# Routing tokens to expert tiles inside the last attention, in place of computing every expert for every token

## What was changed

The block of the expert stage is gone; its work is appended to the second attention's block, whose loops over panels are unrolled.

- While panel w of the second attention is computed, panel w-1 is normalised, panel w-2 transposed and gated, and panel w-3 ranked: products with a triangle of ones count the tokens ahead of each for its two experts, and so give its two rows in the table `xs` in DRAM. GpSimd sends the rows there by indirect DMA, 8 of them for a panel, 128 rows each. The last feature is dropped (normalised features sum to zero, so its weights are taken from the others) and its place holds a constant, whose weights are the biases `b1` and `bg`.
- Panels 0 to 4 form part 0 (48 tiles of 128 rows at most), panels 5 to 7 part 1 (32 tiles). Each of the 80 tiles has one expert; a table made on VectorE tells which, and TensorE and SyncE load addresses from it into registers. Four tiles make a group: 20 groups, the last 8 of part 1.
- Each group's results go back by 4 indirect DMAs to the rows `2 * token + choice` of `ys`; the two rows of a token are then loaded and added to it with their weights.

Core of the diff (`stage_sem` in place of `sem`, index arithmetic and buffers left out):

```diff
+        def send(pool, v):
...
+            pool.wait_ge(placed, v + 1)
+            pool.wait_ge(part_low, v + 1)
+            for n in range(2 * SUB):
+                nc.gpsimd.indirect_dma_start(
+                    out=xs[:, :], out_offset=bass.IndirectOffsetOnAxis(ap=slots[:, v, n:n + 1], axis=0),
+                    in_=xrow[:, v % ROWS_KEPT, n % SUB, :], in_offset=None).then_inc(sent[v % ROWS_KEPT], 16)
...
+                def begin_panel(w):
+                    if w >= 3:
+                        pe.wait_ge(acc_out, 4 * w + 2)
+                        ranks(pe, w - 3, lambda a, b: PS[:, 3, a:b])
+                    pe.wait_ge(acc_out, 4 * w + 1)
+                    pe.wait_ge(const_low, 1)
+                    turn_panel(pe, w - 2, 0)
...
+            def after_masks(dve, w, j):
+                if j == 1 and w >= 3:
+                    place(dve, w - 3)
+                elif j == 2 and w >= 2:
+                    choose(dve, w - 2)
+                elif j == 3:
+                    finish(dve, w - 1)
+                elif j == 4:
+                    dve.wait_ge(summed_used, w + 1)
+                    panel_stats(dve, w - 1)
+                    panel_moments(dve, w - 1)
+                elif j == 5:
+                    panel_root(dve, w - 1)
+                    if w >= 2:
+                        count(dve, w - 2)
...
+            def sync(sp):
...
+                def results(part):
+                    sp.wait_ge(y_sent[part], 16 * PART_TILES[part])
+                    whole = ys[0:2 * N, :].rearrange("(p c n) f -> p c (n f)", p=P, c=PANELS)
+                    for c in PART_PANELS[part]:
+                        sp.dma_start(yk[c // SUB][:, c % SUB], whole[:, c, :]).then_inc(y_back[c], 16)
...
+                load_rows(1)
+                results(0)
+                results(1)
+                store(sp, 1)
...
+            def gpsimd(pool):
+                def give_back(g):
+                    pool.wait_ge(ids_ready, g + 1)
+                    pool.wait_ge(y_in, g + 1)
                     for s in range(SUB):
+                        nc.gpsimd.indirect_dma_start(
+                            out=ys[:, :], out_offset=bass.IndirectOffsetOnAxis(ap=row_to[:, SUB * g + s:SUB * g + s + 1],
+                                                                               axis=0),
+                            in_=y_rows(g)[:, s, :], in_offset=None).then_inc(y_sent[part_of(g)], 16)
+
+                send(pool, FIRST)
+                for g in range(SLOT_GROUPS):
+                    if g in (2, 4):
+                        send(pool, FIRST + g // 2)
+                    give_back(g)
...
+                def hidden(g):
+                    at_col = at_cols[g]
+                    pe.wait_ge(T_in, g + 1)
+                    for b in range(HB):
+                        if g >= 2:
+                            pe.wait_ge(h_low, HB * (g - 2) + b + 1)
+                        bank = 1 + 2 * (g % 2) + b
+                        for s in range(SUB):
+                            for n, (x_part, w_part) in enumerate(PARTS):
+                                last = nc.tensor.matmul(PS[:, bank, s * P:s * P + P],
+                                                        W1_p[:, w_part, bass.ds(at_col[s] + b * P, P)],
+                                                        xT[g % 2][:, x_part, s * P:s * P + P],
+                                                        start=(n == 0), stop=(n == len(PARTS) - 1))
+                        last.then_inc(h_done, 1)
...
+                pe.wait_ge(weights_low, 2)
+                for g in range(SLOT_GROUPS):
...
+                    hidden(g)
+                    if g + 1 < SLOT_GROUPS:
+                        turn_rows(pe, g + 1)
+                    if g == 0:
+                        columns_of(1)
+                    else:
+                        down(g - 1, g + 1)
```

More of the change, by code:

```diff
@@ L58 @@
 BIG = 2.0 ** 100
-SX, SW, SH, SB = 4.0, 64.0, 16.0, 64.0
+SX, SW = 2.0, 16.0
+SH = SX * SW
+HOT = 16.0
+PARTS = ((0, 0), (0, 1), (1, 0))
+ROW = 2 * F + 2
+LAST_F = F - 1
+FIRST = PANELS - 3
+PART_PANELS = (range(FIRST), range(FIRST, PANELS))
+PART_TOKENS = tuple(len(r) * PW for r in PART_PANELS)
+PART_TILES = tuple(2 * len(r) * SUB + E for r in PART_PANELS)
+PART_ROWS = tuple(E * (n + P) + E * P for n in PART_TOKENS)
+PART_BASE = (0, PART_ROWS[0])
+TILE_BASE = (0, PART_TILES[0])
+SLOT_TILES = sum(PART_TILES)
+ROWS_KEPT = 3
+SLOT_GROUPS = SLOT_TILES // SUB
+GROUPS_FIRST = PART_TILES[0] // SUB
+@dataclass
+class Experts:
+    sync: Callable
+    gpsimd: Callable
+    tensor: Callable
+    scalar: Callable
+    vector: Callable
+    turned: Callable
+    first_rows: Callable
 def gnn_moe_kernel(nc, x, adj, W0, a0, Wf, bf, W1, a1, Wg, bg, gbias, We1, be1, We2, be2, out):
@@ L81, in sem, with stage_sem @@
             return ctx.enter_context(nc.semaphore(name))
+        def stage_sem(name):
+            handle = ctx2.enter_context(nc.semaphore(name))
+            assert handle not in spent, name
+            of_stage.append(handle)
+            return handle
         passed = {str(e.engine): sem(f"passed_{n}")
@@ L245, in normalise, with flat, linker, link @@
                                            ALU.subtract, ALU.mult)
+        def flat(buf):
+            return buf.rearrange("p a b -> p (a b)")
+        def linker(eng, semaphore):
+            n = [0]
+            def link(ins):
+                n[0] += 1
+                ins.then_inc(semaphore, 1)
+                eng.wait_ge(semaphore, n[0])
+            return link
+        def clear_spent(pool):
+            for handle in spent:
+                pool.sem_clear(handle)
+        Wg_in = take_raw([E])
@@ new lines, in gnn_moe_kernel @@
+        gate_row = take_raw([E])
+        gate_bias = take_raw([E])
+        b2_rows = take_raw([F])
+        b2_p = take_raw([F], F16, 2)
+        Wg_p = [take_raw([E], F16, 2) for _ in range(2)]
+        before16 = take_raw([P], F16, 2)
+        ident16 = take_raw([P], F16, 2)
+        ones16 = take_raw([P], F16, 2)
+        iota_e = take_raw([E])
+        first_row = take_raw([2, E])
+        next_row_of = take_raw([2, E])
+        home8 = take_raw([TILES])
+        lane = take_raw([1])
+        spill = take_raw([SLOT_TILES])
@@ new lines, in gnn_moe_kernel @@
+        W1_in = take_weights([E, HID])
+        W1_p = take_weights([2, E * HID], F16, 2)
+        W2_in = take_weights([E * HB, F])
+        W2_p = take_weights([2, E * HB * F], F16, 2)
+        W1_last = W2_in.rearrange("p (e b) f -> p e (b f)", e=E)
+        xsb = take([SLOT_GROUPS, SUB, ROW], F16, 2)
+        past = take([PART_TILES[0], E])
+        past_n = take([PART_TILES[0], E])
+        count_e = take([E])
+        more = take([E, FIRST * SUB])
+        tiles_e = take([E])
+        upto = take([E, E])
@@ new lines, in gnn_moe_kernel @@
+        tiles_to = take([E])
+        expert_f = take([SLOT_TILES])
+        place_f = take([SLOT_TILES])
+        left_f = take([SLOT_TILES])
+        row_f = take([SLOT_TILES])
+        keep_f = take([SLOT_TILES])
+        row_i = take([SLOT_TILES], I32)
+        col_i = take([SLOT_TILES], I32)
+        keep_i = take([SLOT_TILES], U32)
+        spill_i = take([SLOT_TILES], U32)
+        hot_t = take([SLOT_TILES], F16, 2)
+        row_to = take([SLOT_TILES], U32)
+        end_i = take_route([2, E], I32)
@@ new lines, in gnn_moe_kernel, with panel_stats @@
+        route_chain = sem("route_chain")
+        counted_in = sem("counted_in")
+        ranks_done = sem("ranks_done")
+        ranks_in = sem("ranks_in")
+        placed = sem("placed")
+        ends_ready = sem("ends_ready")
+        padded = sem("padded")
+        sent = [sem(f"sent{k}") for k in range(ROWS_KEPT)]
+        table_ready = sem("table_ready")
+        route_link = linker(nc.vector, route_chain)
+        factors_link = linker(nc.gpsimd, factors_chain)
+        def panel_stats(dve, v):
+            for s in range(SUB):
+                last = nc.vector.bn_stats(moments[:, s, :], X[:, SUB * v + s, :])
+            route_link(last)
@@ new lines, in panel_moments, with norm_root @@
+        def panel_moments(dve, v):
+            if v:
+                dve.wait_ge(factors_done, v)
+            for s in range(SUB):
+                last = nc.vector.bn_aggr(mean_var[:, s, :], moments[:, s, :])
+            route_link(last)
+            nc.vector.tensor_scalar(var4, mean_var[:, :, 1], EPS, None, ALU.add).then_inc(stats_ready, 1)
+        def norm_root(act, v):
+            act.wait_ge(stats_ready, v + 1)
+            nc.scalar.activation(std4, var4, ACT.Sqrt).then_inc(root_done, 1)
@@ new lines, in norm_parts @@
+        def norm_parts(act, v):
+            act.wait_ge(factors_done, v + 1)
+            if v:
+                act.wait_ge(part_low, v)
+            for s in range(SUB):
+                last = nc.scalar.activation(xn32[:, s, 0:LAST_F], X[:, SUB * v + s, 0:LAST_F], ACT.Identity,
```

(240 more changed lines are left out.)

945 lines of the change are left out of this document (524 added, 421 removed).

## The computation

```python
gate_logits = x_flat @ Wg + bg + bias
topk_vals, topk_idx = jax.lax.top_k(gate_logits, TOP_K)          # TOP_K = 2
topk_w = jax.nn.softmax(topk_vals, axis=-1)
combine = (jax.nn.one_hot(topk_idx, NUM_EXPERTS, dtype=x.dtype) * topk_w[..., None]).sum(axis=1)
h = jax.nn.relu(jnp.einsum('td,edh->teh', x_flat, W1) + b1)      # 8 experts, 128 -> 256
y = jnp.einsum('teh,ehd->ted', h, W2) + b2                       # 256 -> 128
out = jnp.einsum('ted,te->td', y, combine)
...
x = x + _L0_gnn_ref(_layernorm(x, axis=-1), adj, L0_gnn_W, L0_gnn_a)
x = x + _L0_ffn_ref(_layernorm(x, axis=-1)[None], L0_ffn_weight, L0_ffn_bias)[0]
x = x + _L1_gnn_ref(_layernorm(x, axis=-1), adj, L1_gnn_W, L1_gnn_a)
x = x + _L1_ffn_ref(_layernorm(x, axis=-1)[None], L1_ffn_Wg, ...)[0]
```

## The kernel as it stood

| what | value |
|---|---|
| time, median of 3 (lowest to highest) | 805.97 us (805.32 to 806.06) |
| profiled execution, its time and span | 804.55 us, 802.9 us |
| TensorE busy | 704.3 us, 88% of the span |
| VectorE busy | 662.9 us, 83% |
| ScalarE busy | 513.5 us, 64% |
| GpSimd busy | 252.8 us, 31% |
| granted TensorE clock, mean | 0.953 |

### Its profile

One profiled execution on the slowest core, in us unless ns is written; L12 is line 12 of the kernel. 1 busy time (PEld: TensorE's weight loads), 2 busy tenths in 40 slices (PEclk: granted clock), 3 DMA queues, 4 the chain that ended last, 5 costly groups with the idle time before them and its releaser, 6 DMA issues. The chain is left out here.

```text
span 802.9 us, 18853 instructions
## 1 busy us (share of the span) xinstructions
PE 704.3 (88%) x6490; PEld 574.4 (72%) x6490; DVE 662.9 (83%) x1513; ACT 513.5 (64%) x795; POOL 252.8 (31%) x311
## 2 busy tenths in 40 slices
PE   3527899999999988579999999997768899999996
PEld 3426788888888878468888888886655556666664
DVE  4869898989989768898787677779679898989897
ACT  3758877877877634767455545648278556666664
POOL 2324444535533203223022112206003223333332
PEclk9759999999999989799999999999959999999999
DMA  9957798799896000000000000300000001000000
GB/s 158 77 58 54 66 82 76 80 93 80 77 100 56 7 0 1 15 1 15 13 0 13 13 12 1 118 0 0 1 6 1 2 1 27 14 13 13 13 13 15
DMA packets 28801, 27.80 MB, mean 35 GB/s; under 512 B 4240, under 2 KB 24928, under 8 KB 28768
## 3 DMA queue, kind: packets, MB, share of 16 engines
q0 software_dynamic: 18432, 16.79, 24.8%
q1 hardware_dynamic: 10336, 10.61, 5.3%
HBM read 75.46 MB, written 2.26 MB: 97 GB/s over the span
## 5 line engine op out<-in xcount | busy, mean ns | idle before, releaser
L799 PE MATMUL PS<-V,work 128*128 128x258 f16 x4096 | 461.0, 274 | 39.2 <-ACT V L854 31.0
L799 PEld LDWEIGHTS PS<-V,work 128*128 128x128 fp8e4 x4096 | 398.4, 98 | 101.7 <-issue 45.8
L207 ACT ACTIVATE work<-s_row,s_big 128x512 uint8 (+1 forms) x254 | 201.5, 862 | 87.2 <-DVE work L739 86.9
L199 DVE TENSOR_SCALAR work<-s_row,neg_s 128x512 uint8 (+1 forms) x258 | 160.5, 624 | 1.5 <-ACT s_row L508 1.5
L739 DVE TENSOR_TENSOR work<-mask,work 128x512 uint32<-128x512 uint32 x128 | 91.2, 712 | 66.8 <-PE PS L799 56.7
L1113 PEld LDWEIGHTS PS<-mask 128*128 128x128 f16 x1536 | 87.7, 98 | 37.9 <-issue 36.0
L1057 POOL TENSOR_TENSOR mask<-mask 128x512 f16<-128x512 f32 x64 | 69.9, 1092 | 142.3 <-ACT mask L1209 142.3
L1113 PE MATMUL PS<-mask 128*128 128x128 f16 x1536 | 96.4, 219 | 14.2 <-issue 14.2
L900 POOL TENSOR_TENSOR work<-work 128x258 f32<-128x258 f32 x56 | 43.4, 784 | 188.7 <-ACT work L818 188.6
L1099 PE MATMUL PS<-mask 128*128 (+1 forms) x384 | 96.7, 390 | 0.0
L758 DVE TENSOR_TENSOR work<-mask,work 128x512 uint32<-128x512 uint32 x126 | 96.5, 766 | 0.1
(11 more groups left out here) (153 smaller groups left out, 444.4 us busy)
## 6 DMA issues: line engine op xcount, KB each, us to landing
raw<-in_adj POOLq DMA_DIRECT2D x128, 128.0 KB, 6.6
s_row<-s_rows SPq DMA_DIRECT2D x14, 256.0 KB, 3.6
X<-in_x SPq DMA_DIRECT2D x8, 256.0 KB, 5.1
out_x<-X SPq DMA_DIRECT2D x32, 64.0 KB, 1.7
mask<-in_L_ffn_W SPq DMA_DIRECT2D x1, 1024.0 KB, 6.0
mask<-in_L_ffn_W SPq DMA_DIRECT2D x2, 512.0 KB, 7.8
mask<-in_L_ffn_b SPq DMA_DIRECT2D x16, 4.0 KB
work<-in_L_gnn_W SPq DMA_DIRECT2D x2, 64.0 KB, 5.0
```

Of the source, the lines that this page charges most:

```text
L199: last = nc.vector.tensor_scalar(gate8[j % 2][:, :, s], s1_row[:, w % 2, :], neg_s2[:, SUB * j + s:SUB * j + s + 1], float(ONE_BYTE), ALU. ...
L207: last = nc.scalar.activation(gate8[j % 2][:, :, s], s1_row[:, w % 2, :], ACT.Relu, scale=BIG, bias=s2_big[:, SUB * j + s:SUB * j + s + 1])
L799: last = nc.tensor.matmul(acc(ib, m), lhs[:, s, ib * P:ib * P + P], V[m][:, SUB * j + s, :], start=(j == 0 and s == 0), stop=(j == PANELS ...
```

## A guess before measuring

Behind the second attention, GpSimd's indirect transfers were taken to bind rather than TensorE's products: 594 (attention's end) + 5 + 114 + 25 = 738, plus 3 us between span and time, gave 741 us, range 705 to 785.

## On the chip

Change in run time: +0.18%.

The changed kernel takes 807.25 us (median of 20 runs), the kernel before 805.91 us beside it (20 runs): ratio 1.0018, 95% interval 1.001 to 1.0026, slower by 0.2%. The profiled execution has a span of 804.4 us.

The account below looks back on a forecast made before the run.

Parts of the forecast that it names:

- the second one: Second attention: transposes, gate, ranks and panel-start stalls cost about 2 us for each of seven panels, 14 us, ending near 594.
- 75 us for all: Expert products on TensorE behind the attention: 20 groups of 60 products at 63 ns, 3.8 us a group, where 193 us were.
- 104 indirect transfers at 1.1 us, 114 us: GpSimd behind the attention: 24 sends and 80 returns, each estimated at double a plain transfer's 542 ns, outlasting TensorE's 75 us.
- 5 were forecast: Between the attention's end and the transfers: starting the first group adds 5 us.
- The end behind the last return: Kernel's end: landing and load about 8 us, five panels of 8 additions 14 us, last store 3 us; 25 us in the sum.
- The way it was thought to go wrong: GpSimd's indirect transfers: few fit the queue, each waits for an earlier one; 2 us each, 208 us, time 835 us.

## Afterwards

### Why the prediction was wrong

The prediction was 741 us, between 705 and 785, with 0.91 for faster; the changed kernel took 807.25 us and the kernel before 805.91.

**The main cause is a term that the sum did not have.** The bias rides on the 128th feature, so the first expert weights are loaded as two copies of 127 rows (1,016 KB each) in place of one of 128. A copy of 127 rows ran on one DMA engine, at 24 to 25 GB/s: the two took 90 us, from 449.5 to 539.6, in the middle of the second attention, where the load of 128 rows had landed in 6.0 us. SyncE's next issues stuck behind them (40.5 and 43.1 us for one issue), the row that the next panel's masks are made from landed after 49.4 us, GpSimd waited 61.7 us for the weights, and TensorE stood idle for 54.5 us. With both loads cut into 112 and 15 rows, and nothing else changed, the kernel took 749.08 us, 0.9272 of the time before (0.9238 to 0.9305). With one of the two cut, either one, it took 766.65 or 767.97 us.

That is 58 us between the medians, and 55.4 between the two profiled executions (spans of 804.4 and 749.0 us). Of the 55.4, 51.3 are the wait itself (54.5 less the 3.2 that remain), and some 4 a second wait of TensorE, 5.4 us long, for ScalarE, which had itself waited for GpSimd, late with the weights. The granted clock had a mean of only 0.62 over the 20 us that held the restart; what that cost was not measured by itself.

**The step that failed** is the second one, that the attention loses "14 us" to transposes, gate, ranks and stalls, "so that the attention ends near 594". The attention's last products ended at 650.7 us. The sum counted the work that was added to the engines and never the loads, which the change had doubled, cut to 127 rows and put earlier. The full diff showed them: two loads of 127 rows, in SyncE's one queue, ahead of a panel's row that everything waits for. TensorE's last products of the attention, in the kernel before, the changed kernel and the one with both loads spread (start, us):

```profile
569.81 9.41 PE L799 MATMUL PS<-V,work 128*128 128x258 f16 x84
649.67 1.04 PE L1283 MATMUL PS<-V,work 128*128 128x258 f16 x8
594.30 1.04 PE L1285 MATMUL PS<-V,work 128*128 128x258 f16 x8
```

With the loads spread they ended at 595.3 us, against 579.2 in the kernel before: the work added cost 16 us, close to the 14 forecast. The 55.4 us between 650.7 and 595.3 are the whole difference between the two profiled executions; what follows the attention took as long in both.

**The products shrank as forecast, though not as far.** "75 us for all" was forecast for 1,200 products, where 193 us were. The two large kinds alone, 960 of them, took 89.0 us, 93 ns for one of 128 columns where the kernel before needed 63 ns, and with the loads spread TensorE was busy for 96 us from 600 us to the end. That costs no time that shows, because GpSimd is slower still: TensorE's last product ended at 704.2 us, and GpSimd's last transfer started at 733.0.

**GpSimd binds, as forecast, and its transfer was priced too low.** Forecast: 104 indirect transfers at 1.1 us, 114 us. With the loads spread it goes from one to the next with some 0.30 us between them, from 600.75 us until the last one starts at 733.0: 132 us, 1.27 us each. The first transfer in that kernel, and the chain of waits at its end (start, us, what):

```profile
600.75 1.02 POOL L570 DMA_INDIRECT xs<-mask  x1 [14.08 <-DVE mask L562]
```

```profile
731.43 0.30 issue
731.73 0.97 POOL ys L1634
732.71 0.30 issue
733.01 2.25 DMA ys<-work,mask
...
735.27 3.51 DMA V<-ys
738.78 0.03 issue
738.81 1.15 DVE X L1825 x4
```

The first transfer came 5.4 us after the attention's last products, where 5 were forecast; GpSimd had waited 14.1 us for VectorE to finish the places of the sixth panel. The end behind the last return took 16 us, not 25, and this hid half of the error of 18 us in the transfers: 2.3 us of landing, 3.5 us of load, 7 us of additions and 3 us of the last store. The forecast had five panels left to add there, but they are part 0, whose additions GpSimd's issues covered (they ran from 698 to 711 us); only the three panels of part 1 were left. So 595.3 + 5.4 + 132.3 + 16.0 = 749.0 us, the span of that kernel; the forecast sum was 594 + 5 + 114 + 25 = 738. Without the two loads the forecast of 741 us would have been 8 us too low, inside its range, and the 9 us too many at the end are luck in that.

**The way it was thought to go wrong did not happen.** The alternative was that indirect transfers wait for one another in a short queue, at 2 us each. They were issued every 1.27 us and landed after 2.4 us (median of the sends).

### What to carry to other kernels

When a change cuts a row or a partition off a load, read the count that is left: 127 rows of 8 KB took some 42 us where 128 took 6, and with 112 and 15 rows the 58 us were gone. A transfer that moves ahead of others in its queue is not free because it was off the path where it stood before: ask what stands behind it now, and which engine will wait for that. The same slow load in the kernel before, with nothing behind it that was needed soon, left the time at 805.12 us, against 806.54 without it. A stretch with all engines idle and a steady small DMA share, 0.07 of sixteen, was here the mark of a copy on a single engine.

### What the runs showed of the hardware that was not expected

- One stuck copy blocks more than itself: with a 1 MB copy under way on one engine, the next issue of the same queue took 40 to 43 us instead of 0.3, even when it was a small copy or one that otherwise lands in 3 us.
- Reading one row of DRAM 127 times was as fast as reading 127 rows: the issue stuck behind the one or the other took 41.2 and 40.7 us, and the kernel 766.65 and 767.97 us (one run each).
- Indirect transfers of 128 rows took GpSimd 0.97 us, and 0.30 us to the next one, against 0.54 us for the plain ones of the kernel before. They landed sooner, after 2.4 us against 6.8, but the two are not alike: the plain ones bring 128 KB each, in a stretch where the DMA engines were 0.87 busy.
- Products of 128 columns ran at 91 ns each where the weights' address comes from a register (changed kernel, 660 to 700 us), and at 62 ns in the kernel before (640 to 700 us), both at a granted clock of 1.00. Whether the register is the reason was not tried.
